# Two-layer graph kernel: the last scaling of a landing moves to ScalarE, landings start 14 slots apart, the fp32 block becomes the sixth

### What does this kernel compute?

```python
N, D = 8192, 128                                  # x is N x D, adj is N x N, both fp32
msg = x @ W + B
sens = exp(-(1 / adj - 1) ** 2 / (2 * 0.5 ** 2))
x = layernorm(x + where(adj < 1.0, sens, 0.0) @ msg)

h = hyperbolic_linear(x, weight, bias)            # row by row: mobius_matvec, mobius_add, proj
t = logmap0(h)
support = adj @ t
y = proj(expmap0(relu(logmap0(proj(expmap0(support))))))
out = layernorm(x + y)                            # (x - mean) / sqrt(var + 1e-5), over the 128 features
```

### Which lines change?

The last stage of a landing becomes: VectorE computes `-mean * rstd` (four numbers a partition, `s[:, 22]`) and signals; ScalarE, at slot 27 of the landing, does `row * rstd + (-mean * rstd)` with one activation per tile, scale and bias read from memory, and then signals that the row may be stored. Two other ScalarE stages move by one slot (13 to 14, 20 to 21). Landings may start 14 slots apart instead of 16: `LAND_FROM` goes from 12, 34, 50, 66, 82, 98, 114, 130, 146, 162, 178, 194, 210, 226, 242, 258 to 12, 34, 48, 62, 80, 94, 108, 124, 138, 158, 172, 186, 200, 218, 232, 252 (the last slot with a split is 253 in both). The fp32 block of a row is the one at index 5 instead of 4; one row has five blocks only, so there are 13 fp32 blocks past the first row instead of 14, and 107 split blocks instead of 106.

```diff
-WHOLE = (4,)
+WHOLE = (5,)
...
-LAND_SCALAR = (9, 13, 13, 20)
...
-LAND_APART = 16
+LAND_SCALAR = (9, 13, 14, 21, 27)
...
+LAND_APART = 14
...
-SLOTS = LAND_FROM[-1] + max(LAND_VECTOR)
+SLOTS = LAND_FROM[-1] + max(LAND_VECTOR + LAND_SCALAR)
...
+        y_shift_ready = sem("y_shift_ready")
...
+                if stage == 4:
+                    act.wait_ge(y_shift_ready, i + 1)
+                    for t in range(T):
+                        ins = nc.scalar.activation(row[:, t, :], row[:, t, :], ACT.Identity, scale=s[:, 3, t:t + 1],
+                                                   bias=s[:, 22, t:t + 1])
+                    ins.then_inc(y_ready, 1)
...
                 if stage == 9:
                     after_mark()
-                    for t in range(T):
-                        ins = v.tensor_scalar(row[:, t, :], row[:, t, :], moments[:, t, 0:1], s[:, 3, t:t + 1],
-                                              ALU.subtract, ALU.mult)
-                    ins.then_inc(y_ready, 1)
+                    v.scalar_tensor_tensor(q(22), moments[:, :, 0].unsqueeze(1), -1.0, q(3), ALU.mult,
+                                           ALU.mult).then_inc(y_shift_ready, 1)
```

### What did one profiled run look like?

The page is one execution under the profiler, slowest core; times in us unless marked ns, Lnnn a source line. Parts: engine busy times, 40 slices in busy tenths (PEclk is TensorE's granted clock), DMA queues, the critical chain, the costliest instruction groups (busy, mean ns, idle before and its releaser), DMA issues.

```text
span 1838.6 us, 14866 instructions
## 1 busy us (share of the span) xinstructions
PE 1752.9 (95%) x4909; PEld 899.3 (49%) x4909; DVE 1710.8 (93%) x2224; ACT 1676.9 (91%) x1401; POOL 75.7 (4%) x126
## 2 busy tenths in 40 slices
PE   6877989999999999999999999999999999999996
PEld 3432434444444444444444444444444477777775
DVE  7999999999999999999999999999999699999998
ACT  8999999999999999999999999999999477677674
POOL 0000000100000000000000000000000000000000
PEclk8998999999999999999999999999999999999998
DMA  8555877887878887877676676767666799999994
GB/s 335 189 181 224 323 291 306 305 296 272 299 291 297 297 299 256 292 280 271 254 279 249 220 261 251 260 226 263 220 234 221 253 386 388 387 398 400 397 392 165
DMA packets 80254, 524.42 MB, mean 285 GB/s; under 512 B 9585, under 2 KB 10481, under 8 KB 20401
## 3 DMA queue, kind: packets, MB, share of 16 engines
q1 hardware_dynamic: 68688, 491.48, 70.4%
q0 software_dynamic: 11488, 31.99, 6.2%
HBM read 503.78 MB, written 19.66 MB: 285 GB/s over the span
## 4 chain that ended last, share of the span: by engine, by line
PE 37%; DVE 32%; ACT 22%; issue 6%; DMA 3%; SPq 0%; DVEq 0%; ACTq 0%
PE acc L918 22%; DVE pair_lo L798 12%; ACT wt L439 9%; PE acc L958 8%; ACT wt L445 7%; PE acc L945 6%; DVE wt L632 5%; DVE wt L626 5%; ACT wt L433 4%; DMA pair<-in_adj 3%; DVE row L851 1%; DVE row L871 1%; DVE stats L857 1%; ACT pair_hi L513 1%; DVE s L822 1%
## 5 line engine op out<-in xcount | busy, mean ns | idle before, releaser
L918 PE MATMUL acc<-wt,msg 128*128 128x512 f32 x2048 | 923.3, 599 | 57.2 <-DVE wt L632 57.1
L626 DVE SCALAR_TENSOR_TENSOR wt<-pair,wt 128x2048 f32<-128x2048 f32 x256 | 585.5, 2287 | 81.2 <-ACT wt L439 80.3
L918 PEld LDWEIGHTS acc<-wt,msg 128*128 128x128 f32 x2048 | 386.6, 192 | 556.6 <-issue 475.0
L632 DVE SCALAR_TENSOR_TENSOR wt<-pair,wt 128x2048 f32<-128x2048 f32 x256 | 584.5, 2283 | 0.0
L433 ACT ACTIVATE wt<-pair 128x2048 f32<-128x2048 f32 x256 | 485.2, 1895 | 11.9 <-DMA pair<-in_adj 11.7
L445 ACT ACTIVATE wt<-wt 128x2048 f32<-128x2048 f32 x256 | 485.0, 1894 | 2.7 <-DVE wt L626 2.7
L439 ACT ACTIVATE wt<-wt 128x2048 f32<-128x2048 f32 x256 | 484.9, 1894 | 0.0
L958 PE MATMUL acc<-other,tan 128*128 128x512 f32 x648 | 291.3, 592 | 0.0
L798 DVE TENSOR_TENSOR pair_lo<-pair,pair_hi 128x1024 fp32r<-128x1024 f32 x212 | 250.3, 1216 | 1.1
L513 ACT ACTIVATE pair_hi<-pair 128x1024 fp32r<-128x1024 f32 x212 | 211.7, 1050 | 23.2 <-PE acc L1002 21.7
L958 PEld LDWEIGHTS acc<-other,tan 128*128 128x128 f32 x648 | 122.8, 190 | 153.1 <-issue 153.1
(11 more groups left out here) (143 smaller groups left out, 654.0 us busy)
## 6 DMA issues: line engine op xcount, KB each, us to landing
pair<-in_adj SPq DMA_DIRECT2D x383, 1024.0 KB, 5.4
other<-in_adj SPq DMA_DIRECT2D x81, 1024.0 KB, 7.2
early_sums<-part POOLq DMA_DIRECT2D x43, 256.0 KB, 5.5
x_in<-in_x_cols POOLq DMA_DIRECT2D x16, 256.0 KB, 4.2
x_rows<-row POOLq DMA_DIRECT2D x16, 256.0 KB, 5.4
x_in<-x_rows POOLq DMA_DIRECT2D x16, 256.0 KB, 6.2
part<-early_sums POOLq DMA_DIRECT2D x16, 256.0 KB, 7.3
out_y<-row POOLq DMA_DIRECT2D x15, 256.0 KB, 6.0
```

Source lines behind the costliest of these rows:

```text
L626: v.scalar_tensor_tensor(buf, pair[n % NA][:, :, :], 0.5, buf, ALU.subtract, ALU.mult).then_inc(z_ready, 1)
L632: v.scalar_tensor_tensor(buf, pair[n % NA][:, :, :], 1.0, buf, ALU.is_lt, ALU.mult).then_inc(w_ready, 1)
L918: last = mm(acc0[odd][:, :], msg[:, b, t, :], wt[(i * NB + b) % NX][:, t, :], start=(b == 0 and t == 0), stop=(b == NB - 1 and t == T - 1))
```

### What were the times without the change?

| what | value |
|---|---|
| time, median of 3 | 1839.47 us |
| profiled execution: its own time | 1840.47 us |
| profiled execution: span | 1838.6 us |
| PE (TensorE) busy | 1752.9 us, 95% |
| DVE (VectorE) busy | 1710.8 us, 93% |
| ACT (ScalarE) busy | 1676.9 us, 91% |
| DMA, mean over the span | 285 GB/s |
| DMA, last eight of 40 slices but the final one | 386 to 400 GB/s |
| splits, high part: L513 ACT, 128x1024 | 212 instructions, mean 1050 ns |
| splits, low part: L798 DVE, 128x1024 | 212 instructions, mean 1216 ns |
| store of a landed row, issue to landing | 256 KB, median 6.0 us |

### What was expected?

It took TensorE, without a gap in the late phase, as the bound, with VectorE nearly as full. -0.9 - 1.5 + 0.4 = -2.0 us, and about 0.4 us of waits, gave 1837.0 us, range 1833.5 to 1840.5.

### Did it help?

New time over old: 0.9978, so close to no change.

| | before | after |
|---|---|---|
| time, median of 20 runs | 1838.76 us | 1834.49 us |
| ratio after / before, 95% interval | | 0.9978 (0.9972 to 0.9984) |
| profiled execution: its own time, span | 1840.47, 1838.6 us | 1836.57, 1834.7 us |
| start to first split matmul | 1476.1 us | 1476.4 us |
| first to last split matmul (the stretch) | 346.6 us | 343.2 us |

The kernel is faster by 0.22%, 4.0 us of the median of before (the interval is 2.9 to 5.1 us). The lower four lines of the table are read from the starts of TensorE's matmuls in the two traces. A split matmul follows the one before it by 0.227 us; a wait is the time by which a start comes later than is usual for its kind.

The account below looks back on a forecast made before the run.

Parts of the forecast that it names:

- 0.4 us for TensorE's waits: Late phase: a few tenths of TensorE's remaining small waits for low parts may go too, about 0.4 us.
- frees some 15 us there, and little of that reaches the end: Late phase: taking four scalings, together 1.11 us, off VectorE per row frees some 15 us, little of it reaching the end.
- 40.00 us busy in a stretch of 40: Late phase: TensorE has no gap, at full clock, against VectorE's 39.23 us, so TensorE must become shorter.
- One fp32 block becomes a split one, 0.9 us less: TensorE, late phase: an fp32 block takes 3.67 us, a split one of twelve matmuls 2.72 us, so 0.9 us less.
- The added split work on VectorE is covered by what it was freed of: VectorE, late phase: the added split work, two passes of about 1.2 us, is covered by the scalings taken off it.
- Closer landings cost TensorE nothing: TensorE: landings closer together cost it nothing, 0 us, because their transposes are the same.
- the last sum can start 1.5 us earlier: Tail, VectorE: fifteenth landing starts at slot 232 instead of 242, so the last sum starts at 1823.1, not 1824.63: 1.5 us less.
- The last scaling moves to ScalarE, 0.4 us more: Tail: four 128-wide ScalarE passes at 1.2 us against VectorE's 1.11, plus 0.3 us for an extra instruction and handover.
- The way to the slower side: Row released five slots later, next residual add two earlier: VectorE may wait for the store; 1844 us if ten rows pass 0.7.

### Why was the prediction right in its range, and which steps of it were wrong?

The prediction was 1837.0 us (1833.5 to 1840.5), 2.5 us below before; measured were 1834.49 us, 4.0 us below by the ratio. The direction and the range held, but the range also held the time before, so a kernel that gained nothing would have been in it too. Faster by over 0.2% had a chance of 0.33 and within 0.2% one of 0.58; measured were 0.22%, and the interval, 0.16 to 0.28%, reaches to both sides of 0.2%. The sum missed over a third of the gain. Its largest miss, 0.4 us for TensorE's waits where they were 2.6 us, was partly covered by two smaller ones the other way, 0.2 us in the fp32 block and 0.4 us in the scaling.

**The main cause.** What made the kernel faster is the scaling taken off VectorE. VectorE does the landings' work in one order with the low parts of the splits, and it was full, so low parts came late and TensorE's products waited for them. With that part alone in the kernel of before it took 0.9986 of the time (0.9977 to 0.9995), about 2.6 us less; TensorE's waits in the late phase fell from 2.8 to 0.1 us and the split matmuls went through in 343.7 us instead of 346.6. With the scaling put back on VectorE and the two other parts left in, the kernel was slower than before, 1.0022 (1.0012 to 1.0031), with 9.0 us of waits. A second VectorE pass put into every landing of the kernel before, some 10 us of work in all, made it 9.7 us slower. The parts, by the traces, in the order in which they can be added (the stretch runs from the first to the last split matmul, the tail from there to the end of the span, all in us):

| kernel | VectorE busy in the stretch | stretch | tail | sum | against before | measured ratio |
|---|---|---|---|---|---|---|
| before | 340.0 | 346.6 | 16.0 | 362.5 | | 1 |
| scaling on ScalarE | 329.6 | 343.7 | 15.7 | 359.4 | -3.2 | 0.9986 |
| and the sixth block in fp32 | 331.2 | 343.2 | 15.7 | 358.9 | -3.7 | 0.9984 |
| and 14 slots apart (the change) | 331.1 | 343.2 | 15.2 | 358.4 | -4.2 | 0.9978 |
| before, sixth block alone | 343.2 | 351.0 | 15.3 | 366.3 | +3.8 | 1.0021 |
| the change, scaling on VectorE | 345.0 | 352.5 | 14.4 | 366.9 | +4.4 | 1.0022 |
| before, scaling in two passes | 348.1 | 355.1 | 17.7 | 372.8 | +10.2 | 1.0053 |

The second to fourth lines differ by less than the intervals of their ratios; that they are ordered so rests on the traces. The third line also has the two ScalarE stages moved by one slot, which was not tried alone. The two left columns tell which engine sets the pace: in the four kernels with the scaling on VectorE the stretch is VectorE's busy time and 6.5 to 7.8 us, whatever else was changed; in the three with it on ScalarE, VectorE has 12 to 14 us left over and the stretch stays within 0.5 us.

**The step that failed: "frees some 15 us there, and little of that reaches the end", with 0.4 us for TensorE's waits.** 2.6 us reached the end there. The step took "40.00 us busy in a stretch of 40" as proof that TensorE had no gap in the late phase. Two things were wrong with that. The 40 us that it read, from 1740 us on, held none of the waits; from 1540 to 1580 us TensorE was busy for 39.31 us of 40. And busy time shows only part of a wait: the profile draws a split matmul 0.39 us long while the next one starts 0.227 us after it, so a delay of up to 0.16 us does not show as idle at all and a longer one shows short. The wait that ended at 1553.35 us cost 0.8 us and was listed as 0.66; in the whole stretch the view lists 1.4 us of idle TensorE, and the starts give 2.8. What did show it was the chain of waits, which ran through VectorE's low parts for 65.3% of the late phase before the change and through TensorE alone after. The Trainium skill, Perfetto Trace Analysis, section Identifying the Most-Contended Engine, says that the busy share of TensorE's matmuls is not a good measure of how close a kernel is to the roofline, because pipelined instructions look smaller in the trace. This trace agrees that it is no good measure, with half of the waits hidden; the reason here is another one, as the matmuls are drawn longer (0.39 us) than they are apart (0.227 us).

**That little of the freed time reaches the end was right in kind.** The change took 13.7 us of work off VectorE, and TensorE's waits fell by 2.6 us, since with 0.1 to 0.2 us of them left TensorE's own products are the floor. In the other direction there was no such floor: a second pass, 0.66 us more per landing and some 10 us in all, made the kernel 9.7 us slower. The kernel before sat just where the two engines meet, VectorE 39.23 us busy in 40.

**One fp32 block becomes a split one, 0.9 us less.** It was 0.7 us less. The 3.67 us was the drawn length of the block; from start to start it cost 3.44 us, the split one 2.72. In the traces with the scaling on ScalarE the stretch fell by 0.5 us with it.

**The added split work on VectorE is covered by what it was freed of.** Right, and it mattered more than the prediction made of it: without that cover the sixth block in fp32 alone made the kernel slower, 1.0021 (1.0011 to 1.0031), with 7.6 us of waits.

**Closer landings cost TensorE nothing, and the last sum can start 1.5 us earlier because the landing before starts at slot 232.** The sum did start 1.6 us earlier, 0.42 us after the last product's start (2.00 before), and the reason given is sufficient: with the scaling put back on VectorE and the landings left 14 slots apart it started at 0.42 us as well. But it is not needed: with the landings 16 slots apart and the scaling on ScalarE, so that the older one starts at slot 242, it was 0.42 us again, as the freed VectorE was through with the older row in time. Either part earns these 1.6 us, and only once. On top of the moved scaling, closer landings brought 0.5 us, as the older row's scaling no longer stands before the last row's norms on ScalarE. They cost TensorE nothing then, 343.2 us of stretch at either spacing. With the scaling on VectorE they changed where it waited, 4.4 us at the landings' transposes, but not the time: with the sixth block in fp32 it was 1.0022 of before with them (and two ScalarE stages a slot later) and 1.0021 without.

**The last scaling moves to ScalarE, 0.4 us more.** It was 0.8 us more: four passes took 1.65 us, where the estimate from a 512-wide pass was 1.2, and the shift and its handover 0.2 us. One pass took 483 ns and the next started 390 ns after it. The Trainium skill, ScalarE: Activation LUTs, section What ACT_TABLE_LOAD costs, states 186 ns plus 0.833 ns per element, some 93 ns for each operand that is read from a [128, 1] pointer, and 93 ns of overlap between neighbours. Worked out from that page with two pointers and 128 elements an estimate is 479 ns each, 386 ns apart; the trace agrees.

**The way to the slower side, VectorE waiting for a store of 6.0 us.** It exists and is small: 2.0 us of waits in four landings, the longest 0.7 us, with stores that landed 6.6 us after issue. It did not reach TensorE, which waited 0.2 us in all.

### What carries over to other kernels?

Where two engines are both over 95% busy, read the chain of waits for the stretch alone and measure the starts of TensorE's matmuls instead of their busy time: the engine that the chain runs through has a price even when TensorE looks full. Work moved off that engine gains only up to the other engine's floor, but work added to it costs nearly in full, so a part of a change that is harmless behind the relief (here one more split block) can be a loss without it. Try such a part alone and again together with the part that gives it room. And look at busy time in every stretch of a phase: the one that is read may be the one without a wait.

### What did the runs show of the hardware that was not expected?

- A ScalarE pass over 128 x 128 with scale and bias from memory takes 483 ns, against 344 ns for VectorE's subtract and multiply of the same tile. Four of them end after 1.65 us, against 1.11 us.
- Three one-pass products of the split parts cost TensorE 2.72 us per block of four tiles, the fp32 product of the same block 3.44 us, both at full clock.
- In the late phase the DMA engines moved 369 to 414 GB/s in stretches of 40 us, with shares of 0.97 to 1.01, whether TensorE waited or not. With the scaling alone moved to ScalarE, TensorE was not held up by them: its waits were 0.1 us in 343.7 us.
- On VectorE, subtract and multiply of a 128 x 128 tile in one instruction take 344 ns, either of them alone 281 or 282 ns. Splitting the one pass over four tiles into two cost 0.66 us, not another 1.11.
